# Normalized x1 for the gate and up projections: stored by token rows and loaded by transposing DMAs, in place of transposes on TensorE

## The edit

Normalized x1 is kept by token rows: each 128-token tile xb (now two buffers) is stored to DRAM as it is, 32 stores in place of 8, and each of the sixteen loads of xg becomes a transposing DMA. The transposes of xb on TensorE and the copies to xT on VectorE are gone, and the PSUM bank that they used now alternates with the other for the ub transposes. With the room won, xst becomes two buffers of 1024 columns and xs is stored in 64 transfers in place of 128. Beside that, several small steps change place: the layer norm of the first tiles in VectorE's order at the end of the second stage, two subtractions that make the weight T3 (from GpSimd to VectorE, in the second stage), and the small steps that prepare the decays of the recurrence (MID) in the third stage.

```diff
-    xn_d = dmid("xn1", [NB, 128, 8, 512], BF16)
+    xn_d = dmid("xn1", [T, D], BF16)
...
-    xb = at("xb", 110 * K, [128, 1024], BF16)
+    xb = [at(f"xb{i}", (120 + 2 * i) * K, [128, 1024], BF16) for i in range(2)]
...
-    xT = at("xT", 120 * K, [128, 8, 512], BF16)
...
-    xst = [at(f"xst{i}", (90.5 + i) * K, [128, 512], BF16) for i in range(2)]
+    xst = [at(f"xst{i}", o * K, [128, 1024], BF16) for i, o in enumerate((90.5, 145))]
...
-    def pool_b_t3(e, i):
-
-        sl = slice(4 * i, 4 * i + 4)
-        e.wait_ge(pe_dn, 3)
-        e.tensor_sub(W2a[:, sl, 512:1024], W2a[:, 16:32, 512:1024][:, sl, :], W2a[:, sl, 512:1024], saturate=False).then_inc(pool_t3, 1)
...
-        pool_b_t3(e, 2)
-        pool_b_t3(e, 3)
...
         dve_b_1(e, 3)
         dve_b_gs(e, 1)
+        dve_b_t3(e, 0)
+        dve_b_t3(e, 1)
         dve_b_m(e, 3)
-        dve_b_hs(e, 1, (1,))
-        dve_b_gs(e, 2)
-        dve_b_hs(e, 1, (2,))
+        dve_b_hs(e, 1, (1, 2))
...
-            if b % 4 == 3 and s == 13:
+            if b % 4 == 3 and s == 15:
                 mid_q[b // 4, 0] = len(bank_done) - 5
...
-            if b % 4 == 3 and f == 1:
+            if b % 4 == 3 and f == 5:
                 mid_q[b // 4, 1] = len(bank_done) - 5
...
     def sp_c_xn(e, n):
-        if n % 4 == 3:
-            e.wait_ge(dve_xt, n + 1)
-            e.dma_start(out=xn_d[n // 4], in_=xT[:]).then_inc(d_xn, 16)
+        e.wait_ge(dve_c, 10 * n + 8)
+        e.dma_start(out=xn_d[n * 128:(n + 1) * 128, :], in_=xb[n % 2][:]).then_inc(d_xn[n % 2], 16)
...
                 tt, fb = f // 4, f % 4
-                e.wait_ge(dve_xs, i + 1)
-                e.dma_start(out=xs_d[b * 4 + tt, :, fb * 512:(fb + 1) * 512], in_=xst[fb % 2][:]).then_inc(d_xs[fb % 2], 16)
+                if fb % 2:
+                    e.wait_ge(dve_xs, i + 1)
+                    e.dma_start(out=xs_d[b * 4 + tt, :, (fb - 1) * 512:(fb + 1) * 512], in_=xst[fb // 2][:]).then_inc(d_xs[fb // 2], 16)
...
-        if n:
-            e.wait_ge(act_ut, n)
+        if n >= 2:
+            e.wait_ge(act_ut, n - 1)
         for k in range(8):
-            i = e.transpose(psb[0][:, k * 128:(k + 1) * 128], ub[:, k * 128:(k + 1) * 128], idb[:])
+            i = e.transpose(psb[n % 2][:, k * 128:(k + 1) * 128], ub[:, k * 128:(k + 1) * 128], idb[:])
         i.then_inc(pe_ub, 1)
-        if n:
-            e.wait_ge(dve_xt, n)
-        for k in range(8):
-            i = e.transpose(psb[1][:, k * 128:(k + 1) * 128], xb[:, k * 128:(k + 1) * 128], idb[:])
-        i.then_inc(pe_xb, 1)
...
-            i = e.tensor_scalar(xb[:], X[:], mu_all[:, n:n + 1], r_all[:, n:n + 1], op0=ALU.subtract, op1=ALU.mult)
-            if n:
-                i._wait_ge(pe_xb, n)
+            i = e.tensor_scalar(xb[n % 2][:], X[:], mu_all[:, n:n + 1], r_all[:, n:n + 1], op0=ALU.subtract, op1=ALU.mult)
+            if n >= 2:
+                i._wait_ge(d_xn[n % 2], 16 * (n // 2))
             i.then_inc(dve_c, 1)
...
-    def dve_c_xt(e, n):
-        b, tt = n // 4, n % 4
-        if tt == 0 and b:
-            e.wait_ge(d_xn, 16 * b)
-        e.tensor_copy(xT[:, :, tt * 128:(tt + 1) * 128],
-                      psb[1].rearrange("p (k t) -> p k t", t=128))._wait_ge(pe_xb, n + 1).then_inc(dve_xt, 1)
-
-
-    MID = {6: "dt", 9: "sum", 11: "w", 14: "out"}
-    MID_ACT = {7: "softplus", 10: "log", 12: "w", 14: "dec"}
+
+    MID = {6: "dt", 9: "sum", 11: "w"}
+    MID_ACT = {7: "softplus", 10: "log", 12: "w"}
...
-            e.dma_start(out=xg[n % 2][:], in_=xn_d[n % NB]).then_inc(d_xg[n % 2], 16)
+            b = n % NB
+            e.dma_start(out=xg[n % 2][:], in_=xn_d[b * 512:(b + 1) * 512, :], transpose=True).then_inc(d_xg[n % 2], 16)
...
     def dve_d_prog(e):
+        dve_d_decay(e, 0)
+        dve_d_ft(e, 0)
         e.wait_ge(pe_xs, 128)
...
-        dve_d_decay(e, 0)
-        dve_d_ft(e, 0)
+        dve_d_ft(e, 1)
         e.wait_ge(dve_zer, 4)
         dve_d_bw(e, 0)
         dve_d_prep(e, 0)
-        dve_d_ft(e, 1)
         dve_d_ft(e, 2)
```

More of the change, by code:

```diff
@@ L247, in build @@
     d_gt, d_h, d_w2 = sems("d_gt", 2), sems("d_h", 4), sems("d_w2", 4)
-    pool_const, pool_rs_t3, act_lt = sem("pool_const"), sem("pool_rs_t3"), sem("act_lt")
-    pool_rs = pool_rs_t3
+    pool_const, pool_rs, act_lt = sem("pool_const"), sem("pool_rs"), sem("act_lt")
     act_par, act_abs, act_xn, act_th, act_gelu = (sem(f"act_{s}") for s in ("par", "abs", "xn", "th", "gelu"))
@@ L257, in build @@
     d_b2, d_xr3 = d_b2_xr3, d_b2_xr3
-    pool_t3, pe_half = pool_rs_t3, pe_thr_half
+    pe_half = pe_thr_half
     d_gv, d_sv, d_h1, d_xr, d_xo = sems("d_gv", 2), sems("d_sv", 2), d_wb_h1, sems("d_xr", 3), sems("d_xo", 3)
@@ L263, in build @@
         sem(s) for s in ("act_r1", "act_r2", "act_ep", "act_gs", "act_cp", "pool_x", "pool_rd", "pe_dn", "pe_svt"))
-    d_gu, d_brow, d_xn, d_dt = (sem(f"d_{s}") for s in ("gu", "brow", "xn", "dt"))
+    d_gu, d_brow, d_dt = (sem(f"d_{s}") for s in ("gu", "brow", "dt"))
+    d_xn = sems("d_xn", 2)
     d_xs, d_z, d_mid = sems("d_xs", 2), sems("d_z", 2), sems("d_mid", 2)
-    dve_zer, dve_c, dve_xt, dve_dt, dve_bt, dve_xs, dve_mid = (
-        sem(f"dve_{s}") for s in ("zer", "c", "xt", "dt", "bt", "xs", "mid"))
+    dve_zer, dve_c, dve_dt, dve_bt, dve_xs, dve_mid = (
+        sem(f"dve_{s}") for s in ("zer", "c", "dt", "bt", "xs", "mid"))
     act_ut, act_bc, act_z, act_mid = (sem(f"act_{s}") for s in ("ut", "bc", "z", "mid"))
     pool_c = sem("pool_c")
-    pe_ub, pe_xb, pe_dt, pe_bc, pe_bt, pe_z, pe_xs, pe_mid = (
-        sem(f"pe_{s}") for s in ("ub", "xb", "dt", "bc", "bt", "z", "xs", "mid"))
+    pe_ub, pe_dt, pe_bc, pe_bt, pe_z, pe_xs, pe_mid = (
+        sem(f"pe_{s}") for s in ("ub", "dt", "bc", "bt", "z", "xs", "mid"))
     d_wd = sem("d_wd")
@@ L290, in build @@
     XCB = 80
-    T3B = 8
     HALFB = 2
@@ L868, in sp_b_c @@
             sp_c_load(e, 1)
+        if Q in (59, 61, 62):
+            sp_c_xn(e, {59: 0, 61: 1, 62: 2}[Q])
         if Q in (57, 59, 61, 62):
@@ L948, in pool_b @@
                 pool_b_x(e, 4 * p + i)
-                if p == 14 and i == 0:
-                    pool_c_r(e, 0)
-        pool_c_r(e, 1)
+                if p == 14 and i < 2:
+                    pool_c_r(e, i)
         pool_b_x(e, 59)
@@ L1045, in pe_b_pair @@
             pe_c_trans(e, 2)
-        e.wait_ge(dve_t, 14)
-        e.wait_ge(pool_t3, T3B + 2)
+        e.wait_ge(dve_t, 16)
         e.wait_ge(dve_bh, 4 * (p - 1) + 3)
@@ L1188, in dve_b_pair @@
         if p == 1:
-            dve_b_1(e, Q)
-            dve_b_t3(e, 0)
-            dve_b_t3(e, 1)
+            dve_b_gs(e, Q - 2)
+            dve_b_t3(e, 2)
+            dve_b_t3(e, 3)
         dve_b_3(e, Q - 1)
@@ L1194, in dve_b_pair @@
         dve_b_3(e, Q)
-        if p > 1:
-            dve_b_1(e, Q)
+        dve_b_1(e, Q)
+        dve_b_3(e, Q + 1)
         dve_b_add(e, p, 0)
         dve_b_hs(e, p, (4,))
-        dve_b_3(e, Q + 1)
         dve_b_add(e, p, 1)
@@ L1214, in dve_b_last @@
         dve_b_3(e, 56)
+        dve_b_3(e, 57)
         dve_b_add(e, 14, 0)
         dve_b_hs(e, 14, (4,))
-        dve_b_3(e, 57)
         dve_b_gs(e, 56)
@@ L1224, in dve_b_last @@
         dve_c_ln(e, 0, (3,))
+        dve_c_ln(e, 1, (1,))
         dve_b_hs(e, 15, (1,))
         dve_b_gs(e, 58)
-        dve_b_hs(e, 15, (2, 3))
-        dve_c_xt(e, 0)
-        dve_c_ln(e, 1, (1,))
+        dve_b_hs(e, 15, (2,))
+        dve_c_ln(e, 1, (2, 3))
+        dve_b_hs(e, 15, (3,))
         dve_b_gs(e, 59)
-        dve_c_ln(e, 1, (2, 3))
         dve_c_ln(e, 2, (1,))
-        dve_c_xt(e, 1)
+        dve_c_ln(e, 2, (2, 3))
         dve_b_add(e, 15, 0)
         dve_b_hs(e, 15, (4,))
-        dve_c_ln(e, 2, (2, 3))
         dve_b_gs(e, 60)
+        dve_c_ln(e, 3, (1,))
+        dve_c_ln(e, 3, (2, 3))
         dve_b_add(e, 15, 1)
-        dve_c_ln(e, 3, (1,))
         dve_b_gs(e, 61)
-        dve_c_xt(e, 2)
-        dve_c_ln(e, 3, (2,))
         dve_b_add(e, 15, 2)
-        dve_c_ln(e, 3, (3,))
         dve_b_gs(e, 62)
-        dve_c_xt(e, 3)
         dve_b_gs(e, 63)
@@ L1315, in act_b @@
             act_b_a(e, Q + 1, (0,))
+            act_b_c(e, Q + 1)
             act_b_copy(e, p, 2)
             act_b_a(e, Q + 1, (1,))
-            act_b_c(e, Q + 1)
             act_b_2(e, Q + 2)
@@ L1385, in sp_c @@
                 e.wait_ge(dve_c, 320)
-                e.wait_ge(pe_xb, 32)
-                e.wait_ge(d_xn, 128)
+                e.wait_ge(pe_ub, 32)
+                for j in range(2):
+                    e.wait_ge(d_xn[j], 16 * 16)
                 sp_d_xg(e, 0)
@@ L1535, in dve_c_next @@
                 dve_c_ln(e, n, (part,))
-        for n in at_tile(b, t, 4):
-            dve_c_xt(e, n)
-    def dve_c_xt(e, n):
-        b, tt = n // 4, n % 4
-        if tt == 0 and b:
-            e.wait_ge(d_xn, 16 * b)
-        e.tensor_copy(xT[:, :, tt * 128:(tt + 1) * 128],
```

(28 more changed lines are left out.)

## What the kernel has to compute

```python
x = L0_attn_x                                   # (8, 4096, 1024) float32
# layer 0 (recurrent)
xn = _layernorm(x, axis=-1)
s = _L0_attn_ref(xn, ...)                       # gates, scan over time
g = _silu(_L0_ffn_ref(xn, W1, b1, W2, b2))      # ternary weights, gelu
x = x + s * g                                   # x1 in the kernel
# layer 1 (recurrent)
xn = _layernorm(x, axis=-1)                     # "normalized x1": xb, xT, xn1 in the kernel
s = _L1_attn_ref(xn, ...)                       # xn + mamba2(layer norm of xn): u, z, xs, B, C, dt in the kernel
g = _silu(_L1_ffn_ref(xn, w_gate, w_up, w_down))
x = x + s * g
# _L1_ffn_ref(x, ...):
gate = jnp.einsum('bsd,hd->bsh', x, wg); up = jnp.einsum('bsd,hd->bsh', x, wu)
h = jax.nn.silu(gate) * up
return jnp.einsum('bsh,dh->bsd', h, wd)
```

## Baseline

| | before |
|---|---|
| median of 3 runs (lowest, highest), us | 2858.72 (2854.07, 2984.05) |
| profiled execution, its own time, us | 2854.69 |
| its span, slowest core, us | 2853.1 |
| spans of the 8 cores, us | 2843.5 to 2853.1 |
| granted TensorE clock, mean of each core | 0.98 to 0.994 |
| busy: TensorE, VectorE, ScalarE, GpSimd | 95%, 62%, 43%, 17% |
| chain that ended last: TensorE, VectorE, DMA | 82%, 7%, 5% |
| DMA: moved, mean rate | 515.89 MB, 181 GB/s |

### Its profile

How to read it: one execution, slowest core, us unless ns; L and a number is a source line. 1 busy time by engine, 2 the same in 40 slices (tenths; PEclk the granted TensorE clock), 3 DMA queues, 4 the chain that set the end, 5 groups by cost and what they waited for, 6 DMA issues and landing times.

```text
span 2853.1 us, 40510 instructions; the slowest of 8 cores (2843.5 to 2853.1 us)
## 1 busy us (share of the span) xinstructions
PE 2707.7 (95%) x13654; PEld 1276.5 (45%) x13654; DVE 1767.0 (62%) x2781; ACT 1218.1 (43%) x1904; POOL 480.2 (17%) x479
## 2 busy tenths in 40 slices
PE   2589999998999989998999999999999999999998
PEld 1244444444444444444444444444444444444444
DVE  4854466589889974444443566666666637666666
ACT  4655555585666644334345243333333411221221
POOL 1001111135555542111110000000000011121111
PEclk9999999999999999999999999999999999999999
DMA  9378888566888776554433466645566564544543
GB/s 293 113 214 275 260 264 267 189 188 186 242 250 240 215 212 182 140 152 129 138 112 135 124 170 169 198 142 155 160 188 177 164 149 132 168 154 145 173 148 122
DMA packets 271033, 515.89 MB, mean 181 GB/s; under 512 B 24561, under 2 KB 149745, under 8 KB 267634
## 3 DMA queue, kind: packets, MB, share of 16 engines
q1 hardware_dynamic: 239442, 426.50, 47.8%
q0 software_dynamic: 31392, 86.80, 13.4%
HBM read 360.27 MB, written 185.20 MB: 191 GB/s over the span
## 4 chain that ended last, share of the span: by engine, by line
PE 82%; DVE 7%; DMA 5%; issue 2%; SPq 2%; ACT 1%; POOL 0%; DVEq 0%; POOLq 0%; ACTq 0%
PE ps L1797 12%; PE ps L585 11%; PE ps L1802 11%; PE ps L1012 9%; PE ps L2044 9%; PE ps L1469 7%; PE ps L2080 6%; PE ps L1497 6%; SPq L469 2%; DMA xs<-xst 1%; PE ps L1759 1%; DMA xt<-x 1%; PE ps L1763 1%; DVE W1t L636 1%; DMA wbp<-W1T 1%
## 5 line engine op out<-in xcount | busy, mean ns | idle before, releaser
L585 PE MATMUL ps<-xnT,W1t 128*128 128x512 bf16 x2048 | 464.1, 383 | 16.3 <-DVE W1t L636 10.3
L585 PEld LDWEIGHTS ps<-xnT,W1t 128*128 128x128 fp8e4 x2048 | 201.5, 99 | 251.8 <-issue 28.2
L1885 DVE TENSOR_TENSOR hgs<-sg,ps 128x512 bf16<-128x512 bf16 x192 | 131.8, 687 | 294.0 <-PE ps L1802 192.4
L1943 ACT ACTIVATE sg<-ps 128x512 bf16<-128x512 f32 x192 | 111.6, 597 | 426.7 <-PE ps L1797 426.4
L777 ACT ACTIVATE hst<-ps,b1s 128x512 bf16<-128x512 f32 x256 | 173.2, 689 | 187.7 <-PE ps L585 187.7
L1469 PE MATMUL ps<-uT,wz 128*128 128x512 bf16 x1024 | 227.6, 381 | 0.3 <-DVE xst L1603 0.3
L1497 PE MATMUL ps<-wx,uT 128*128 128x512 bf16 x1024 | 226.6, 381 | 0.0
L1797 PE MATMUL ps<-xg,wga 128*128 128x512 bf16 x768 | 181.8, 379 | 3.9 <-ACT sg L1943 3.0
L1603 DVE TENSOR_TENSOR xst<-ps,bx 128x512 bf16<-128x512 f32 x128 | 86.7, 689 | 155.6 <-DMA xs<-xst 78.8
L1797 PE MATMUL ps<-xg,wgb 128*128 128x512 bf16 x768 | 181.7, 379 | 0.0
L1802 PE MATMUL ps<-xg,wua 128*128 128x512 bf16 x768 | 181.4, 379 | 0.0
(11 more groups left out here) (269 smaller groups left out, 4511.6 us busy)
## 6 DMA issues: line engine op xcount, KB each, us to landing
h<-hst SPq DMA_DIRECT2D x128, 256.0 KB, 4.2
wst<-W2T POOLq DMA_DIRECT2D x64, 512.0 KB, 7.0
bq<-h SPq DMA_DIRECT2D x64, 512.0 KB, 10.7
gt<-thx SPq DMA_DIRECT2D x56, 512.0 KB, 4.2
hg<-hgs SPq DMA_DIRECT2D x48, 512.0 KB, 4.0
hq<-hg SPq DMA_DIRECT2D x64, 384.0 KB, 3.3
xt<-x SPq DMA_DIRECT2D x32, 512.0 KB, 7.3
wbp<-W1T SPq DMA_DIRECT2D x16, 1024.0 KB, 27.2
```

The lines of the kernel that those rows point to most:

```text
L585: i = e.matmul(psum[fbank(n)][:], W1t[dc][:, ft * 128:(ft + 1) * 128], xnT[b % 2][:, dc, :], start=(dc == 0), stop=(dc == 7))
L1885: e.tensor_mul(hgs[j][:, :, ft % 4, :], sg[i % 2].rearrange("p (c t) -> p c t", t=128), psum[2 + i % 2].rearrange("p (c t) -> p c t", t=12 ...
L1943: e.activation(sg[i % 2][:], psum[i % 2][:], AF.Silu, scale=1.0 / 127.0)._wait_ge(pe_g, i + 1).then_inc(act_g, 1)
```

## Expected

The prediction took TensorE, gapless from 1240 to 1285 us, to bound the kernel where the change acts. Its sum was 2858.7 - 14 (transposes) - 5 (waits) + 1 (T3 and reordered steps) = about 2840 us, range 2820 to 2880.

## On the chip

The edit saved 1.2% of the run time.

The kernel after takes 2823.76 us (median of 20 runs, lowest 2819.42), against 2858.72 us for the kernel before; run by run on the same chips the ratio is 0.9875, with a 95% interval of 0.985 to 0.9899, so about 36 us less. In some runs of either kernel one die runs several per cent longer at a lower clock; the ratio compares only the other runs.

The account below looks back on a forecast made before the run.

Parts of the forecast that it names:

- within 2%: Whole kernel: the forecast class for a time within 2% of the kernel before, given a chance of 0.81.
- the largest term, the transposes: TensorE, mostly third stage: eight xb transposes per 128 tokens removed, 32 groups, 14 us less.
- eight transposes cost 0.44 us, 32 groups 14 us, nearly all comes off the end: TensorE: xb transposes removed, most of them in the gapless stage, so nearly all of 14 us is won.
- wider xs stores relieve only VectorE, which has slack: xs stores: widening them helps only VectorE, which has slack; no term in the sum.
- 5 us of these 20 us of waits are won: TensorE's waits before the ub transposes (14.9 us) and L1489 (5.2 us): 5 us of these 20 won.
- the T3 subtractions and the reordered steps may cost 1 us: Subtractions for T3 moved from GpSimd to VectorE, and reordered steps around them: may add 1 us.
- a transposing load can be five times slower before it is waited for: xg loads: plain ones land in 8.6 us, 48 us each are available, so five times slower is still hidden.
- The rival: Transposing loads exceed 48 us or hold their queue, about 6 us each of sixteen: 2935 us; slower by over 2%: 0.14.

## Review

### Why the prediction was right on the time, and wrong on where it comes from

The prediction was 2840 us, 19 us less than before, with a range of 2820 to 2880. Measured were 2823.76 us, 36 us less. The side, the range and "within 2%" hold; the sum is half of what came. That the time fell inside the range is in part luck: the largest term, the transposes, gave nothing by itself, and two parts that the sum held for nothing or for a loss gave the most.

**Main cause.** The gain is not that of replacing the transposes by itself; most of it is waits of TensorE that ended, and the low clock behind them. The transposing loads alone, with every order as before, gave a ratio of 1.0007 (0.9987 to 1.0027). All the rest of the change, with the transposes still on TensorE, gave 0.9907 (0.9873 to 0.9941), about 27 us less. Put in last, the loads are worth 9 to 11 us (the third stage falls from 502.0 to 483.4 us, the second and the fourth give 1.7 and 5.4 back), so what a part is worth depends on what else is in place. Three things carry the 36 us. First, the order at the end of the second stage: alone it shortens that stage from 473.6 to 460.2 us. Second, the transposing loads together with the wide xs stores: the third stage falls from 507.0 to 492.2 us. Third, the later decay steps: alone they bring the third stage to 499.9 us. In the kernel after the second stage is 14.7 us shorter, the third 23.6, and the fourth 1.6 longer.

**Step "eight transposes cost 0.44 us, 32 groups 14 us, nearly all comes off the end": size right, condition missed.** TensorE's busy time in the third stage did fall by 11 to 19 us on the four cores read (core 7: 495.2 before, 478.5 after). With the loads alone the stage won only 3 us: TensorE now waited 6.8 to 12.6 us for the tile ub, against 4.9 to 7.5 before, and the granted clock of the stage on core 7 was 0.98 against 0.99. A gapless engine says that its own work counts, not that nothing stands close behind it.

**Step "wider xs stores relieve only VectorE, which has slack": wrong, and the most instructive miss.** VectorE was busy for 43% of the third stage (217.4 of 506.7 us on core 7), but on that core it stood 79 us there before xst buffers, in 40 waits of up to 7.3 us, and ub is written by the same engine, in the order of its program. Adding the wide stores to the transposing loads took 11.6 us off the third stage and removed TensorE's waits for ub on all 8 cores. The slack was real as an average and absent at the moment when ub was due. The wide stores with the transposes still on TensorE were not run alone; that they would pay there too is not shown.

**Step "5 us of these 20 us of waits are won": too small.** The waits were read right, but priced at their own length. Waits of 9.8 us at the end of the second stage went with a granted clock of 0.89 over 45.4 us; with the new order alone this stretch lasts 32.0 us at a clock of 1.00 (medians of 8 cores 45.7 and 32.0). So waits of about 10 us cost 13.7. Behind the wait of 4.17 us the granted clock was 0.50 from 1071.3 to 1075.3 us, and 16 matmuls took 5.76 us; from 1077.3 us it was 1.00, and the next 16 took 3.62. The Trainium skill (TensorE: Matmul & The Clock Gate, "Part 1: The HAM clock gate") tells of two levels of clock, 1.2 and 2.4 GHz, set by how busy the engine has been. This trace agrees: 0.50 and 1.00 are these two levels, and the low one follows the wait. The later decay steps gave 7.1 us where the waits for R (the tile of the decays) that they remove were 5.2. The change also brought a wait of its own, which the prediction did not name: at the end of the second stage VectorE stands 2.6 to 8.3 us before an xb buffer until its row store has landed, and TensorE behind it 2.2 to 8.0 us for ub, on all 8 cores. The same stretch lasts 36.4 us in the kernel after (median), and 32.0 with the new orders and no row stores.

**Step "the T3 subtractions and the reordered steps may cost 1 us": wrong in sign.** The order at the end of the second stage gave 13.4 us in that stage. The order within the pairs, with these subtractions, had it 2.4 us shorter, which is no more than two profiles differ there, so neither a gain nor the loss of 1 us is seen. By itself, though, the order at the end kept nearly nothing of the whole (0.999, 0.9977 to 1.0002), since TensorE then stood 4.5 to 8.3 us for a z buffer early in the third stage. The store that frees this buffer stands in SyncE's queue behind a load (bx) that waits for the last stores of x1; this load was issued 9.1 to 12.4 us after the stage's start before, and 20.4 to 24.6 with the new order. In the kernel after it is 14.7 to 19.1 us, and TensorE waits for the z buffer 2.5 to 4.9 us on four cores, 0.7 on one and not at all on three. So a part of this loss is still there: the third stage is 485.4 to 488.6 us on the four cores and 480.6 to 481.4 on the others. Moving that load back in the queue was not tried.

**Step "a transposing load can be five times slower before it is waited for": held.** The loads land in 10.5 us against 8.6. TensorE never waits for xg. The rival, loads that hold back what stands behind them in the queue, is real but small: each holds the queue for 7.4 us (median; plain 0.46). The fourth stage is 5.4 us longer with transposing than with plain loads when all else is new, and 5.7 when all else is old; that is 0.35 us for each of sixteen loads, where the rival needed 6. It doesn't fall on each load: TensorE stands one or two times per core for sg, ScalarE's output for the gate, 2.1 to 7.9 us in all, and on none with plain loads and all else new. The Trainium skill (Advanced Engine Details and Errata, "X-Bar Transpose (TRN2)") says that transposing DMAs are as fast as regular ones. This trace agrees only in part: the landing takes 10.5 us against 8.6 in the middle and 29.0 against 15.3 at the most, and the measurement decides. That the held queue is what costs the 5 us, and not the later landing or the busier DMA engines, is argued from the traces and was not isolated.

**What was not in the sum.** The fourth stage has a new order at its start (VectorE's decay and first product of gate and up before its waits for the stores, and first gate products that wait for single PSUM banks), and it starts faster: from the first gate product to the first product with Cx 17.7 us before and 14.5 after on core 7. With the transposes on TensorE and all else new the fourth stage is 791.8 us against 795.6. This gain of 3.8 us pays most of what the loads cost; the new order was not run alone.

### What to carry to other kernels

Before crediting work taken from the busiest engine, look at the engines that feed it in order: what do they stand before, and is the tile that the busy engine needs next behind that step? Here the removal paid only once a store with two small buffers no longer held VectorE. Price a wait on TensorE with the stretch behind it, at the clock that its rows show. When a stage is made to begin earlier, look in the DMA queue for what its first stores stand behind: here a load that waits for the stage before took most of the gain back. And treat a change of order listed beside the main change as a change of its own: here it was worth more than the headline.

### What the runs showed of the hardware that was not expected

A transposing load of 1 MB from DRAM keeps the issuing queue for 4.8 to 18.4 us on the slowest core (median 7.4), a plain one for 0.46 (at most 1.67), though in the middle it lands only 2 us later; whatever is behind it in the queue waits. It also comes with small packets: those under 512 B went from 24561 to 89713 over the span, for the same 515.8 MB, and are 23537 with everything new but the transposing loads and the row stores. The DMA engines were busy for 0.62 to 0.65 of the fourth stage, on the 8 cores, where they were for 0.56 to 0.59 before, at 161 to 163 GB/s in both. The queue in the kernel after:

```profile
1703.42 18.42 SPq L1661 DMA_TRANSPOSE xg<-xn  x1
1721.94 0.65 SPq L1672 DMA_DIRECT2D hg<-hgs  x1
1722.68 2.36 SPq L1682 DMA_DIRECT2D yf<-yst  x1
1725.20 0.46 SPq L1643 DMA_DIRECT2D Lb<-Lr  x1
```
